# Linear attention on one core: where the keys are turned, their maximum taken and their exponentials raised

## The diff under test

The turned keys move ahead of the old image's `Y0`, both in `ORDER` and in the calls. With that, `KT0`, `KT1` and `Y0` change banks. On VectorE `k_max` moves from behind `stats(0)` to just behind the last `q_sum`, ahead of the normings. On ScalarE both exponentials are raised first and the two copies to `q0` follow. The new semaphore `ek_ready` counts the exponentials and replaces `q0_ready`: `EKT0`, `EKT1` and `k_scale` wait for it, while the scores wait until the key banks are emptied, which is now at the copies to `q0`. No instruction is added or taken away.

```diff
--- before.py
+++ after.py
@@ -767,7 +767,7 @@
-                     (1, "S2"), (1, "S3"), (1, "MIX"), (0, "VW0"), (0, "VW1"), (0, "VW2"), (2, "Y0"), (0, "KT0"), (0, "KT1"), (2, "Y1")]
+                     (1, "S2"), (1, "S3"), (1, "MIX"), (0, "VW0"), (0, "VW1"), (0, "VW2"), (0, "KT0"), (0, "KT1"), (2, "Y0"), (2, "Y1")]
...
@@ -843,7 +843,7 @@
                     def turn_ek(name, c):
-                        emptied(pe, f"KT{c}", now)
+                        w(pe, "ek_ready", 2 * now + c + 1)
...
                     def scores(name, m):
                         emptied(pe, "QST1", now)
-                        w(pe, "q0_ready", 2 * now + 2)
+                        emptied(pe, "KT1", now)
...
                     job("VW2", values, 2)
-                    job("Y0", result, 0)
                     job("KT0", turn_keys, 0)
                     job("KT1", turn_keys, 1)
+                    job("Y0", result, 0)
                     job("Y1", result, 1)
...
-                    def keys_out(c):
+                    def keys_raised(c):
                         done(act, f"KT{c}", new)
                         w(act, "kmax_ready", new + 1)
                         if new:
+                            done(act, "EKT1", new - 1)
+                        act.activation(ek[:, c * CHUNK:(c + 1) * CHUNK], bank(n, f"KT{c}")[:, :], ACT.Exp,
+                                       bias=nkmax[:, 0:1], accum_out=ksum[:, c:c + 1]).then_inc(S["ek_ready"], 1)
+
+                    def q0_out(c):
+                        if new:
                             done(act, "S3", new - 1)
-                            done(act, "EKT1", new - 1)
-                        b = bank(n, f"KT{c}")
-                        act.activation(q0[0:HD, c * CHUNK:(c + 1) * CHUNK], b[0:HD, :], ACT.Copy).then_inc(S["q0_ready"], 1)
-                        read(0, act.activation(ek[:, c * CHUNK:(c + 1) * CHUNK], b[:, :], ACT.Exp,
-                                               bias=nkmax[:, 0:1], accum_out=ksum[:, c:c + 1]))
+                        read(0, act.activation(q0[0:HD, c * CHUNK:(c + 1) * CHUNK], bank(n, f"KT{c}")[0:HD, :], ACT.Copy))
...
                         values_out(2)
-                        keys_out(0)
-                        keys_out(1)
+                        keys_raised(0)
+                        keys_raised(1)
+                        q0_out(0)
+                        q0_out(1)
...
                     def k_scale():
-                        emptied(dve, "KT1", now)
+                        w(dve, "ek_ready", 2 * now + 2)
...
                         q_sum(3)
+                    if new is not None:
+                        k_max()
                     if n + 2 < BATCH:
                         norm(n + 2, 0)
                         norm(n + 2, 1)
                     if old is not None:
                         add(0)
                         stats(0)
-                    if new is not None:
-                        k_max()
-                    if old is not None:
                         add(1)
```

More of the change, by code:

```diff
@@ L777, in attention @@
                  ("done0", "done1", "done2", "act_read0", "act_read1", "act_read2", "dve_read0", "dve_read1", "dve_read2", "bordered",
-                  "ht_ready", "kv_ready", "kmax_ready", "q0_ready", "u_raw", "u_ready", "q_exp", "q_inv", "qs_ready",
+                  "ht_ready", "kv_ready", "kmax_ready", "ek_ready", "u_raw", "u_ready", "q_exp", "q_inv", "qs_ready",
                   "s_shift", "s_exp", "s_inv", "s_ready", "down_added", "chain")}
```

## The computation

```python
q = h @ Wq.T                      # h: layer norm of an image's tokens
kv = h @ Wkv.T                    # keys and values are the same numbers
lout = local_attn(q[head 0], kv[head 0], kv[head 0])
qs = softmax(q, axis=-1) * d ** (-0.5)        # over a head's 16 channels
ks = softmax(k, axis=-2)                      # over the image's 1024 tokens
ctx = einsum('bhnd,bhne->bhde', ks, v)
gout = einsum('bhnd,bhde->bhne', qs, ctx)
y = concatenate([lout, gout]) @ Wproj.T + bproj
x = x + y
```

## The kernel as it stood

| | before |
|---|---|
| median of 3 runs | 860.4 us (859.71 to 861.89) |
| profiled execution, its own time | 859.3 us |
| its span, first to last instruction | 857.5 us |
| mean granted clock of TensorE | 0.959 |
| busy: PE, DVE, ACT, POOL | 89%, 70%, 54%, 54% |

### Profiler output for the unedited kernel

How to read it: one execution, slowest core, us unless ns; L and a number is a source line. 1 busy time by engine, 2 the same in 40 slices (tenths; PEclk the granted TensorE clock), 3 DMA queues, 4 the chain that set the end, 5 groups by cost and what they waited for, 6 DMA issues and landing times.

```text
span 857.5 us, 20264 instructions
## 1 busy us (share of the span) xinstructions
PE 760.2 (89%) x5349; PEld 645.8 (75%) x5349; DVE 601.8 (70%) x2017; ACT 462.6 (54%) x1260; POOL 459.3 (54%) x519
## 2 busy tenths in 40 slices
PE   4888989847688899897999999999989999999993
PEld 2333333236688898886889989999989999999992
DVE  5699988855568776676668877555544656688886
ACT  4232333025665667754575647667666555566661
POOL 1111111104677788797127777477777774456663
PEclk9799999968799999998999999999999999999997
DMA  6011000031000000000201112332323332346674
GB/s 189 26 35 40 24 0 0 1 86 45 2 1 1 1 2 2 2 1 1 67 7 55 54 54 65 81 86 82 86 76 86 101 93 68 91 138 169 182 207 130
DMA packets 60360, 52.24 MB, mean 61 GB/s; under 512 B 9612, under 2 KB 53348, under 8 KB 60260
## 3 DMA queue, kind: packets, MB, share of 16 engines
q1 hardware_dynamic: 50688, 33.24, 14.8%
q0 software_dynamic: 8448, 17.45, 5.9%
q10 hardware_dynamic: 1124, 0.34, 0.2%
HBM read 28.30 MB, written 22.69 MB: 59 GB/s over the span
## 4 chain that ended last, share of the span: by engine, by line
PE 63%; DVE 6%; issue 5%; ACT 3%; DMA 1%; POOL 0%; DVEq 0%; SPq 0%; ACTq 0%; POOLq 0%
PE bank L1560 10%; PE bank L1909 7%; PE bank L1533 5%; PE bank L1546 5%; PE bank L1535 5%; PE bank L1534 5%; PE bank L829 3%; PE bank L863 2%; PE bank L1518 2%; PE bank L1892 2%; PE bank L1865 2%; PE bank L1894 2%; PE bank L1893 2%; PE bank L870 1%; PE bank L835 1%
## 5 line engine op out<-in xcount | busy, mean ns | idle before, releaser
L1464 POOL DMA_INDIRECT mixed<-yt,sidx x136 | 131.4, 966 | 88.5 <-ACT yt L1618 55.2
L1560 PE MATMUL bank<-w2T,hmt 128*128 (+1 forms) x816 | 113.7, 275 | 0.0
L639 DVE TENSOR_TENSOR res<-bank,norm 128x512 f32<-128x512 f32 x144 | 95.2, 686 | 18.2 <-PE bank L391 16.5
L1560 PEld LDWEIGHTS bank<-w2T,hmt 128*128 128x128 f32 (+1 forms) x816 | 102.0, 192 | 0.1
L1637 DVE TENSOR_TENSOR hm<-bank,sl 128x342 f32<-128x342 f32 x136 | 69.8, 513 | 37.2 <-ACT sl L1585 33.9
L489 POOL TENSOR_TENSOR redu<-redu_full,redu 32x512 fp32r<-32x512 f32 x16 | 20.2, 1277 | 130.3 <-ACT redu L461 130.3
L1631 DVE TENSOR_TENSOR xl<-bank,xh 128x128 fp32r<-128x128 f32 x136 | 39.4, 290 | 63.9 <-ACT xh L1580 60.8
L1315 POOL DMA_INDIRECT xs<-hx,didx x64 | 61.8, 966 | 33.3 <-issue 18.9
L391 PEld LDWEIGHTS bank<-redu,w_taps 128*128 128x128 f32 x144 | 25.3, 193 | 71.8 <-DVE res L639 44.9
L391 PE MATMUL bank<-redu,w_taps 128*128 128x512 f32 x144 | 64.0, 485 | 14.5 <-DVE res L639 13.6
L1585 ACT ACTIVATE sl<-bank 128x342 f32<-128x342 f32 x136 | 62.1, 457 | 16.6 <-PE bank L1535 5.9
(11 more groups left out here) (313 smaller groups left out, 2138.7 us busy)
## 6 DMA issues: line engine op xcount, KB each, us to landing
xg<-xs SPq DMA_DIRECT2D x136, 65.0 KB
res<-mixed SPq DMA_DIRECT2D x14, 512.0 KB, 4.4
stage<-in_x SPq DMA_DIRECT2D x8, 512.0 KB, 4.1
out<-tok SPq DMA_DIRECT2D x14, 256.0 KB
mixed<-yt,sidx POOLq DMA_INDIRECT x136
res<-in_L_ffn_w SPq DMA_DIRECT2D x1, 1364.0 KB, 6.7
raw<-in_L_ffn_w SPq DMA_DIRECT2D x8, 128.0 KB
w2T<-in_L_ffn_w SPq DMA_DIRECT2D x8, 128.0 KB
```

The source lines that it names most:

```text
L639: dve.tensor_tensor(prod[t].rearrange("p (h w) -> p h w", w=SIDE), tapb[g % TB][:, :].rearrange("p (h w) -> p h w", w=SIDE), norm[s][:, 16 ...
L1464: pool.indirect_dma_start(mixed, bass.IndirectOffsetOnAxis(sidx[n % RY][:, :], 0), yt[n % RY][:, :], None).then_inc(scattered[n % RS], 16)
L1560: ins = pe.matmul(y_bank(n)[:, 0:P], hmt[n % 2][0:m, k, :], w2T[0:m, c], start=(k == 0), stop=(k == len(HT) - 1))
```

## A guess before measuring

TensorE, busiest, waits in a circle for raised keys behind VectorE's maximum and ScalarE's exponentials. Steps 2 to 6 15.1, step 2's clock 1.4, steps 0 and 1 6.1, step 7 1.0: 23.6 us off 859.3 gives 835.7, range 831 to 842.

## Timing with the edit

The edit saved 2.8% of the run time.

The changed kernel takes 834.47 us (median of 4 runs, 831.77 to 838.01) against 860.06 us (858.34 to 861.89, 4 runs) of the kernel before beside it: a ratio of 0.9717, with a 95% interval of 0.9691 to 0.9744. Its profiled execution took 833.5 us, with a span of 831.7 us and a mean granted clock of 0.972.

The account below looks back on a forecast made before the run.

Parts of the forecast that it names:

- The releaser: Ahead of the exponentials ScalarE waits for VectorE's maximum; the rival that it does not: 851 to 855 us, chance 0.03.
- The full step: Attention steps 2 to 6: EKT1 starts 3.01 us sooner, so a step shrinks from 23.72 to 20.71 us.
- Steps 0, 1, 2 and 7: Raised keys 2.9 and 3.2 us earlier in steps 0, 1; step 2 3.0 + 1.4 with clock; step 7 1.4 on TensorE.
- step 7's gain: TensorE loses 1.4 us of waits in step 7; between 0.4 and 1.4 come through, taken as 1.0.
- here I add nothing: VectorE's eight normings beside four normalise take 2.11 us, no longer than usual, so no extra time was added.
- 1.2 us of cover at `PT1`: add(1) ends at 274.81, TensorE wants the bank of Y1 for PT1 at 276.0: 1.2 us of cover.
- The rival that ends on the slower side: Normings wait for GpSimd's normalise, PT1 comes 5.1 us late in steps 2 to 6: 861.2 us; chance 0.03 above 862.
- ScalarE's cover behind `PT0`: ScalarE finishes the turned queries 0.7 us before the scores; rival that they are late: 841 to 846 us, chance 0.10.
- Holding at 2.4 GHz in steps 0 and 1: Clock stays high behind TensorE's shorter waits for EKT0: up to 4.5 us more, 831.2 us, chance 0.12.
- The forecast's own case: Clock falls again behind the EKT0 waits of steps 0 and 1: 835.7 us, 833 to 839, chance 0.70.

Follow-up runs that it names:

- the kernels with the turns of the identity: Extra identity turns ahead of EKT0, keeping TensorE working: on the kernel before 857.13 us, ratio 0.9983; on the changed kernel 835.06 us, ratio 0.9724.
- the swap: GpSimd's q_out(2), q_out(3) put ahead of normalise(2), normalise(3): on the changed kernel 834.63 us; on it with Y0 ahead of the turned keys 835.92 us.
- the kernel before, filled: The kernel before with 52, 60 and five times 18 identity turns ahead of EKT0 in steps 0, 1 and 2 to 6: 857.13 us, ratio 0.9983.
- the whole change with the swap: The changed kernel with GpSimd's q_out(2), q_out(3) ahead of normalise(2), normalise(3): 834.63 us, ratio 0.9712.
- the swap without the key order: The changed kernel with Y0 again ahead of the turned keys and q_out(2), q_out(3) ahead of normalise(2), normalise(3): 835.92 us, ratio 0.973.

## Afterwards

### Why the prediction was right

**The releaser.** That the maximum, not "issue", held ScalarE was inferred from two starts 0.16 us apart. It is shown: moving the maximum alone gave some 18 us, moving the exponentials alone about 2, and ScalarE's first piece starts 1.49 to 1.56 us behind the maximum in each of the four kernels.

**The full step.** 20.71 us was predicted, 20.67 measured, and 20.67 to 20.87 when the same kernel was run again. The sum held because TensorE is full once the wait is gone: no price of an exponential or a hop was left on its path.

**Steps 0, 1, 2 and 7.** 2.9, 3.2, 4.4 and 1.4 us were predicted, 2.9, 3.1, 4.4 and 1.3 measured. Of step 7's gain 0.6 us were given back instead of 0.4, where the scales meet GpSimd's additions. VectorE and GpSimd at the end of step 7 answer to the earlier trace rows:

```profile
357.96 2.29 DVE L118 TENSOR_SCALAR rguess<-rguess 128x48 int32<-128x48 int32 x1
```

```profile
357.83 2.36 POOL L1104 TENSOR_TENSOR tok<-tok,res 128x1024 f32<-128x1024 f32 x1
```

In both kernels two of the scales' operations in turn wait out two such additions, so the end of GpSimd's second addition sets when the rest can run, as the prediction supposed.

**The mis-sized terms.** Of the normings the prediction said "here I add nothing". They grew by 0.55 us in the step shown of the profile after and by 1.31 in that of the run again. Starting 1.5 us later they meet `q_out`, and beside `normalise` itself they don't always take 2.11 us. The second row already said so: its 2.71 us lie beside four `normalise` (218.58 to 221.66) up to the last 0.1 us. In the step shown of the profile after this left 0.7 of the 1.2 us of cover at `PT1` (`add(1)` ends at 260.06, `PT1` starts at 260.75), in some steps of the run again none. The rival that ends on the slower side thus had its mechanism in part, with `normalise` and `q_out` as partners and a small price: at worst 0.2 us a step. ScalarE's cover behind `PT0`, given as 0.7 us at the scores, was about 0.5, and it ended at `QK0`, which the prediction had not looked at.

**The clock.** Holding at 2.4 GHz in steps 0 and 1 was a rival with a chance of 0.12, and in the profile after it came partly true, for 3.3 us. The same kernel run again shows that this is not settled by the change: it differs from one execution to another. Its waits for the raised keys are the same 2.9 and 3.5 us long; TensorE in both, and the windows of about 4 us behind each wait, first of the changed kernel:

```profile
195.98 1.30 PE L849 MATMUL bank<-cst,ek 128*128 128x128 f32 x8 [2.90 <-ACT ek L984]
...
216.01 1.30 PE L849 MATMUL bank<-cst,ek 128*128 128x128 f32 x8 [3.51 <-ACT ek L984]
```

```profile
195.98:200.00 4.02, 3.54 (x20) 2.99 (x21) 4.02 (x7) 3.66 (x8) 3.94 (x6) 0.68 0.18 46
216.01:220.00 3.99, 3.73 (x29) 3.21 (x30) 2.19 (x8) 3.99 (x10) 3.99 (x10) 1.00 0.01 4
```

then of the whole change again:

```profile
200.40 1.94 PE L849 MATMUL bank<-cst,ek 128*128 128x128 f32 x8 [2.89 <-ACT ek L984]
...
221.13 1.94 PE L849 MATMUL bank<-cst,ek 128*128 128x128 f32 x8 [3.51 <-ACT ek L984]
```

```profile
200.40:204.42 4.02, 4.02 (x19) 4.02 (x20) 1.97 (x9) 3.65 (x8) 3.94 (x6) 0.50 0.09 23
221.13:225.12 3.99, 3.98 (x19) 3.99 (x20) 2.19 (x8) 3.91 (x10) 3.99 (x10) 0.50 0.02 4
```

The forecast's own case, low behind both, is the second one. There the stretch from the first `HT0` to the MLP's first product took 187.26 us against 210.36 before: 23.1 us gained, where 23.6 were predicted. That the profile after gained more was luck with the clock. The exponentials alone say the same of shorter waits: five of about 1.7 us in steps 2 to 6, with a lower clock behind two of them. The Trainium skill (TensorE: Matmul & The Clock Gate, Part 1) says that activity releases the higher level; the kernels with the turns of the identity agree, at 1.00 in the stretches named above.

**Left open.** The stage behind the attention, with the same code, took 462.6 to 466.4 us in the profiles, which blurs all totals by more than the swap is worth. Part of it is the clock: in the profile with 466.4 us (the kernel before, filled) the stretch from 700.30 to 703.80 us ran at 0.51, while the same work ran at 1.00 before (703.20 to 706.60), and some 1.5 us were lost there. Why the clock fell there, and the rest, stays open.

### What to carry to other kernels

In a pipelined step, look for the circle: which short piece on a half-busy engine releases the busiest one, and what stands ahead of it that nobody needs yet. Move that piece, then ask who lies behind it now, and beside which instructions of other engines the displaced work will run. A part that is worth nothing alone (the key order) can be worth 0.5 to 0.7 us a step beside another, so parts are judged by leaving them out of the whole as well as by adding them to the kernel before.

### What the runs showed of the hardware

VectorE's normings stretch by what lies beside them. Eight took 2.14 us with nothing on GpSimd (at 182.61 in the profile after). Beside `normalise` alone, a multiplication by a value per partition, eight took 2.11 us in steps 1 to 5 of the kernel before, 2.29 in the whole change with the swap and 2.31 or 2.69 in turn in the swap without the key order: the same pair of operations does not always cost the same. With `q_out`, a product of two tiles that took 1.09 us for two, among them it was up to 3.42 us.

A single operation on 128x1 values (L1191) took 1.63 us and ended with GpSimd's addition (260.88 + 1.63 = 262.51, against 260.14 + 2.36 = 262.50); the shortest of its eight executions in that profile took 0.15. The Trainium skill (SBUF — State Buffer, Who interferes with whom) says that of two instructions of VectorE and GpSimd that need the ports they share, the one issued first keeps them for its whole length and the other is blocked; it counts `tensor_scalar`, the operation of the normings, among those that can need them. The traces agree beside the additions. Beside `q_out` they nearly do: two normings took 1.23 us beside its last two products (306.14 to 307.23). Beside `normalise` they agree only in part: the longest row of eight, 2.69 us, grew by 0.55 beside four instructions that took 3.04 us together.
